# A four-layer gated cross-attention kernel: early context, key and value steps, fp4 weight steps and one eviction put in another order

### What is the reference?

```python
x = x + tanh(g_xattn[0]) * L0_xattn(layernorm(x), ctx)   # l2-normed scores, softmax, tanh and sigmoid gates
x = x + tanh(g_ffn[0])   * L0_ffn(layernorm(x))          # base linear + top-2 of 8 LoRA experts
x = x + tanh(g_xattn[1]) * L1_xattn(layernorm(x), ctx)   # q * decayed running sum of ctx * ctx
x = x + tanh(g_ffn[1])   * L1_ffn(layernorm(x))          # top-2 of 8 experts, 128 -> 512 -> 128, gelu
x = x + tanh(g_xattn[2]) * L2_xattn(layernorm(x), ctx)   # below
x = x + tanh(g_ffn[2])   * L2_ffn(layernorm(x))          # fp4-quantized weights and activations
x = x + tanh(g_xattn[3]) * L3_xattn(layernorm(x), ctx)
x = x + tanh(g_ffn[3])   * L3_ffn(layernorm(x))          # top-2 of 8 experts + shared expert

def L2_xattn(latents, context):                          # 16 heads of 64
    lat = layernorm(latents) * ln_l_w + ln_l_b
    ctx = layernorm(context) * ln_c_w + ln_c_b
    q = lat @ Wq
    k, v = split(ctx @ Wkv)
    attn = softmax(clip(q @ k.T * scale, -11, 11))
    return (attn @ v) @ Wo + bo
```

### Which lines change?

Seven moves in the list and one in an eviction. The transposes of the normed context (`turn_c`) come after both `gates0`, and their low half after the transposes of f0. The key product `k 0` goes from before the gates' combination to just ahead of `k 1`, and the key lows go later by one place or more. The low half of weight piece 5 goes from before the first routing to behind layer 1's routing. The value product `v 1` goes from before the experts to behind them, and `v_low` 1 to 3 go later. Within an expert, both pieces' highs, then the first weight steps, then the pieces' lows are listed. The 30 fp4 weight steps stand in experts 0 to 6 and not in expert 7. For the norm a2, ScalarE evicts one f32 copy, and VectorE makes the f16 high half from it, where ScalarE evicted both before.

```diff
--- before.py
+++ after.py
@@ -115,9 +115,6 @@
 
 
 def order_of_steps():
-    def pieces(a, z):
-        return [(s, i) for i in range(a, z) for s in ("piece", "piece_low")]
-
     def turn(name):
         return [("turn", (name, j)) for j in range(TT)]
 
@@ -140,24 +137,25 @@
     o += [("norm", "c")] + both("leaky") + both("square0") + [("piece", 0), ("piece_low", 0), ("exp_scale", 0)]
     o += [("gates_x", 0), ("bias", 0)] + both("exp0") + both("mix0") + [("bias_low", 0), ("gates_bias", 0), ("norm_end", "c")]
     o += [("gate_tanh", 0), ("rec", 0), ("piece", 1), ("piece", 2), ("piece", 3)] + both("weigh0") + [("piece_low", 1), ("piece_low", 2)]
-    o += both("turn_w0") + [("turn_c", 0)] + both("gates0") + [("turn_c_low", 0), ("piece_low", 3), ("k", 0)]
-
-    o += both("combine0") + [("norm", "f0"), ("piece", 4), ("k_low", 0), ("norm_end", "f0"), ("piece_low", 4)] + turn("f0")
-    o += [("logits0", 0), ("base_x", 0), ("piece", 5), ("piece_low", 5), ("route", "0"), ("lora_scale", 0)] + both("lora") + both("base0")
-
-    o += [("k", 1)] + both("add_base0") + [("norm", "a1"), ("k_low", 1), ("k", 2), ("norm_end", "a1")]
-    o += [("norm", "f1"), ("k_low", 2), ("k", 3), ("norm_end", "f1"), ("v", 0), ("v", 1)] + turn("f1")
-    o += [("k_low", 3), ("v_low", 0), ("logits1", 0), ("v_low", 1), ("route", "1"), ("h", 0), ("h", 1), ("h", 2)]
-
-
-    fill = [pieces(6 + 2 * e, min(8 + 2 * e, len(PIECES))) for e in range(E)]
+    o += both("turn_w0") + both("gates0") + [("turn_c", 0), ("piece_low", 3)]
+
+    o += both("combine0") + [("norm", "f0"), ("piece", 4), ("norm_end", "f0"), ("piece_low", 4)] + turn("f0")
+    o += [("turn_c_low", 0), ("logits0", 0), ("base_x", 0), ("route", "0"), ("piece", 5), ("lora_scale", 0)] + both("lora") + both("base0")
+
+    o += [("k", 0), ("k", 1)] + both("add_base0") + [("norm", "a1"), ("k", 2), ("norm_end", "a1")]
+    o += [("norm", "f1"), ("k_low", 0), ("k", 3), ("norm_end", "f1"), ("v", 0)] + turn("f1")
+    o += [("k_low", 1), ("k_low", 2), ("logits1", 0), ("route", "1"), ("h", 0), ("h", 1), ("h", 2), ("k_low", 3), ("v_low", 0), ("piece_low", 5)]
+
+
+    fill = [range(6 + 2 * e, min(8 + 2 * e, len(PIECES))) for e in range(E)]
+    early = (2, 2, 2, 2, 3, 3, 3, 0)
     for e in range(E):
-        o += [("h", u) for u in (2 * e + 3, 2 * e + 4) if u < NU] + [("o", e)] + fill[e] + weight_ops(2)
-        o += ([("add_o", e - 1)] if e else []) + weight_ops(2)
-
-    o += [("v", 2), ("v", 3), ("k3", 0), ("v3", 0), ("add_o", E - 1)]
-
-    o += [("norm", "a2"), ("v_low", 2), ("norm_end", "a2"), ("v_low", 3)] + turn("a2") + [("k3_low", 0), ("v3_low", 0), ("bq", 0)] + [("q", 0), ("q", 1), ("s", 0), ("e", 0)]
+        o += [("h", u) for u in (2 * e + 3, 2 * e + 4) if u < NU] + [("o", e)] + [("piece", i) for i in fill[e]] + weight_ops(early[e])
+        o += [("piece_low", i) for i in fill[e]] + ([("add_o", e - 1)] if e else []) + weight_ops(early[e] and 2)
+
+    o += [("v", 1), ("v", 2), ("v", 3), ("k3", 0), ("v3", 0), ("add_o", E - 1)]
+
+    o += [("norm", "a2"), ("v_low", 1), ("norm_end", "a2"), ("v_low", 2)] + turn("a2") + [("v_low", 3)] + [("k3_low", 0), ("v3_low", 0), ("bq", 0)] + [("q", 0), ("q", 1), ("s", 0), ("e", 0)]
     for j in range(NJ + 3):
         o += [("q", j + 2)] * (j + 2 < NJ) + [("p", j)] * (j < NJ) + [("s", j + 1), ("e", j + 1)] * (j + 1 < NJ)
         o += [("av", j - 1), ("heads", j - 1)] * (0 <= j - 1 < NJ) + [("turn_o", j - 2)] * (0 <= j - 2 < NJ)
@@ -558,8 +556,7 @@
                     if n == "a2":
 
                         b = until_filled(act, "turn", k)
-                        a.activation(col(QTF, j), b[:, 0:P], ACT.Identity, bias=vec("ln_l_b"), scale=vec("ln_l_w"))
-                        a.activation(col(QTH, j), b[:, 0:P], ACT.Identity, bias=vec("ln_l_b"), scale=vec("ln_l_w"))\
+                        a.activation(col(QTF, j), b[:, 0:P], ACT.Identity, bias=vec("ln_l_b"), scale=vec("ln_l_w"))\
                             .then_inc(EV["qT_high"], 1)
                     elif n == "f1":
                         high(("turn", k), col(QTF, j), "qT_f1")
@@ -843,6 +840,8 @@
                     no = 2 * QT_STEPS.index(n) + j + 1 if n in QT_STEPS else 0
                     if n == "a2":
                         dve.wait_ge(EV["qT_high"], no)
+                        n = mark(V.tensor_copy(col(QTH, j), col(QTF, j)))
+                        after(n)
                         V.tensor_tensor(col(QTL, j), col(QTF, j), col(QTH, j), ALU.subtract).then_inc(EV["qT_low"], 1)
                     elif n != "f1":
                         low(("turn", k), col(QTL, j), col(QTH, j), "qT_low", "qT_high", no)
```

### What does the profiler show before the change?

The page is one execution under the profiler, slowest core; times in us unless marked ns, Lnnn a source line. Parts: engine busy times, 40 slices in busy tenths (PEclk is TensorE's granted clock), DMA queues, the critical chain, the costliest instruction groups (busy, mean ns, idle before and its releaser), DMA issues.

```text
span 149.0 us, 2517 instructions; the slowest of 8 cores (146.6 to 149.1 us)
## 1 busy us (share of the span) xinstructions
PE 102.2 (69%) x851; PEld 74.9 (50%) x851; DVE 107.8 (72%) x356; ACT 76.6 (51%) x188; POOL 20.0 (13%) x41
## 2 busy tenths in 40 slices
PE   0155764596999999994699898882290494629952
PEld 0033423265899999972356676661040382404541
DVE  2567898799247479898568999987859745556682
ACT  3269462164996676316797999930432111414330
POOL 7231001011000000001033543320100001010000
PEclk9999997579999999999758999998555559555699
DMA  4799999990000000000000000000000000000001
GB/s 92 166 281 286 321 322 342 308 325 18 0 0 0 4 0 0 0 0 2 4 0 0 4 0 4 2 4 0 0 0 0 0 2 0 0 0 0 0 4 35
DMA packets 3280, 9.42 MB, mean 63 GB/s; under 512 B 500, under 2 KB 1140, under 8 KB 3268
## 3 DMA queue, kind: packets, MB, share of 16 engines
q1 hardware_dynamic: 3268, 9.26, 20.5%
HBM read 9.13 MB, written 0.13 MB: 62 GB/s over the span
## 4 chain that ended last, share of the span: by engine, by line
DVE 41%; PE 30%; issue 12%; ACT 10%; DMA 3%; POOL 2%; POOLq 0%; SPq 0%; DVEq 0%; ACTq 0%
PE bank L1240 8%; PE bank L1248 6%; PE bank L1138 5%; DVE experts L1004 5%; DVE experts L1000 3%; DMA ctx_turned<-ctx_turned_dram 3%; PE bank L1124 2%; DVE experts L1010 2%; POOL rstd L504 2%; PE bank L1320 2%; PE bank L1126 2%; DVE experts L709 2%; PE bank L1125 2%; DVE x L992 2%; DVE stats L717 1%
## 5 line engine op out<-in xcount | busy, mean ns | idle before, releaser
L1138 PE MATMUL bank<-identity,normed 128*128 128x128 f32 x14 | 4.7, 385 | 20.6 <-DVE normed L839 15.6
L504 POOL TENSOR_TENSOR rstd<-var_eps,minus_half 128x2 f32<-128x2 f32 x8 | 5.6, 695 | 87.4 <-DVE var_eps L820 53.3
L852 DVE TENSOR_TENSOR weights_lo<-weights_stage,weights_hi 128x512 f16<-128x512 f32 (+4 forms) x17 | 9.9, 600 | 9.5 <-ACT weights_hi L536 9.4
L615 ACT ACTIVATE hidden<-bank,vectors 128x256 f32<-128x256 f32 x32 | 13.0, 478 | 6.8 <-PE bank L1240 6.6
L1248 PE MATMUL bank<-experts,hidden 128*128 128x128 f32 x128 | 16.4, 279 | 0.0
L1248 PEld LDWEIGHTS bank<-experts,hidden 128*128 128x128 f32 x128 | 16.0, 192 | 0.5
L1240 PE MATMUL bank<-qT_affine,experts 128*128 128x256 f32 x64 | 15.4, 386 | 0.0
L1138 PE MATMUL bank<-identity,experts 128*128 128x128 f32 x36 | 8.4, 337 | 10.0 <-DVE experts L755 5.7
L527 ACT ACTIVATE experts<-bank 128x256 f16<-128x256 f32 (+3 forms) x24 | 9.5, 405 | 10.0 <-PE bank L1138 9.2
L1138 PEld LDWEIGHTS bank<-identity,normed 128*128 128x128 f32 x14 | 2.2, 157 | 23.5 <-DVE normed L839 10.9
L1240 PEld LDWEIGHTS bank<-qT_affine,experts 128*128 128x128 f32 x64 | 11.6, 190 | 1.4
(11 more groups left out here) (276 smaller groups left out, 296.9 us busy)
## 6 DMA issues: line engine op xcount, KB each, us to landing
experts<-experts_dram SPq DMA_DIRECT2D x8, 512.0 KB, 12.6
weights_stage<-weights_dram SPq DMA_DIRECT2D x2, 640.0 KB, 19.2
weights_stage<-weights_dram SPq DMA_DIRECT2D x2, 512.0 KB, 7.2
weights_stage<-weights_dram SPq DMA_DIRECT2D x1, 580.0 KB, 19.7
fp_weight_rows<-fp_rows_dram SPq DMA_DIRECT2D x1, 576.0 KB, 17.0
weights_stage<-weights_dram SPq DMA_DIRECT2D x1, 424.0 KB, 6.3
weights_stage<-weights_dram SPq DMA_DIRECT2D x1, 320.0 KB, 19.7
bias_rows<-bias_rows_dram SPq DMA_DIRECT2D x1, 131.2 KB
```

The lines of the kernel that those rows point to most:

```text
L615: z = a.activation(HF[:, k % NH, i * T:(i + 1) * T], b[:, i * T:(i + 1) * T], ACT.Gelu, bias=VEC[:, m:m + 1], scale=1.0)
L852: V.tensor_tensor(WL[:, c:c + n], STAGE[:, c:c + n], WH[:, c:c + n], ALU.subtract).then_inc(piece_low, 1)
L1138: i = nc.tensor.transpose(b[0:rows, n * P:(n + 1) * P], src, IDENT[:, :])
```

### What were the times without the change?

| what | value |
|---|---|
| time, median of 3 runs | 150.79 us (150.61 to 151.03) |
| the profiled execution's own time | 150.85 us |
| its span, slowest core (core 7) | 149.0 us |
| spans of the 8 cores | 146.6 to 149.1 us |
| VectorE busy | 107.8 us (72%) |
| TensorE matmul busy | 102.2 us (69%) |
| ScalarE busy | 76.6 us (51%) |
| GpSimd busy | 20.0 us (13%) |
| chain of waits | VectorE 41%, TensorE 30%, issue 12%, ScalarE 10% |

### What happened to the run time?

Faster: a run takes 0.55% less time than it did.

The changed kernel takes 149.82 us (median of 9 runs, 148.93 to 150.57) against 150.81 us of the kernel before (9 runs, 150.54 to 151.28): ratio 0.9945, 95% interval 0.992 to 0.9971, so 0.8 us less by the ratio. Timed again later, 12 runs beside 20 of the kernel before, the ratio was 0.993 (0.9902 to 0.9959); one of the 12 (155.38 us, with the cores of one die at 153.2 to 153.6 us and a granted clock of 0.78 to 0.83, the others at 145.9 to 147.1 us and 0.90 to 0.91) and one of the 20 (151.94 us, 1.7% above the fastest) are left out of the ratio.

What follows compares the result with a forecast made beforehand. A chain led by VectorE's order bounds it up to the experts and behind them, full TensorE between (36 to 66 us). Gains of 0.95 and 0.35 us sum to 1.3: 150.8 - 1.3 = 149.5 us, range 148.5 to 150.6.

Steps and rivals of the forecast that it cites:

- The gates' combination 0.2 us earlier: Before the experts: half a weight piece and the context's low half no longer hold the gates' combination; 0.2 us gained.
- The weight low out of the first routing's way, 0.4 us: Before the experts: the 0.69 us piece leaves, a 0.43 us context low takes its place in mostly idle time; 0.4 us.
- The key low out of x's way, 0.35 us: Before the experts: the key low at 31.47 stands ahead of x at 32.08, its rstd ready at about 31.7; 0.35 us.
- The experts only shift: In the experts, 36 to 66 us, TensorE is full and its work unchanged, so the stretch only shifts.
- Behind the experts about 0.35 us of 1.1 stay: Up to q's low half: 0.7 us from weight steps, some 0.4 from the eviction; added VectorE work leaves about 0.35.
- The attention and all behind it only shift: From the attention on: nothing gained or lost there, the stretch only shifts.
- the sum of 1.3 us: Whole kernel: 0.95 us before the experts plus 0.35 us behind them, taken from 150.8 us.
- The strongest way to not faster: Before the experts: slow key and value products hold the f1 transposes 1.3 us, ending at 150.8; within 0.3% 0.18, slower 0.07.

Runs made afterwards that it cites:

- that second part alone: The kernel before with the 30 fp4 weight steps in seven experts and ahead of the pieces' lows: 149.97 us against 150.46, ratio 0.996.
- the front part alone: The kernel before with the new order up to the experts and the moved value products; weight steps and eviction as before: 150.17 us against 150.46, ratio 0.9982.

### Why was the prediction right, and where a step of it was not?

The forecast was 149.5 us in a range of 148.5 to 150.6, against 149.82 us measured, faster by 0.5% (ratio 0.9945, interval 0.992 to 0.9971). The direction and the main mechanism hold. Two terms were mis-sized, two stretches that were taken to only shift did not, and one risk was in fact at work on some cores. That the sum nearly fits is in part luck, as these errors offset each other.

The main cause of the gain is what it named: work that stood in VectorE's order ahead of the steps that the chain needs. Ahead of the experts, with a weight low, a context low and a key low out of the way, layer 1's feed-forward norm was ready 0.65 us earlier in each of the kernels with the new order there (17.35 instead of 18.00 us after the first weighted context). Behind the experts, with no weight quantization left in the last expert, the last additions ended 0.93 us after the last expert product instead of 1.53. With that second part alone the kernel took 149.97 us against 150.46 (ratio 0.996, interval 0.9942 to 0.9978). With the front part alone, the moved value product included, it took 150.17 against 150.46 (ratio 0.9982, interval 0.9947 to 1.0016), which doesn't show a gain by itself. With both parts and the old eviction it took 149.55 us (ratio 0.9935, interval 0.9918 to 0.9951), 0.4 us less than with the back part alone, though the intervals still touch.

Step by step:

- *The gates' combination 0.2 us earlier.* Held: 0.20 us at the norm behind it.
- *The weight low out of the first routing's way, 0.4 us.* Mis-sized: the routing's gain grew by 0.1 us only, from 0.20 to 0.32. VectorE does not start the routing when its queue is free but when TensorE's logits are done, and after the change it sat idle 0.24 us for them. The prediction priced the step by the length of what was taken away and not by when its other input was ready.
- *The key low out of x's way, 0.35 us.* Held: 0.34 us more.
- *The experts only shift.* Missed: TensorE lost 0.20 us inside the first ten expert products on every core (4.60 us instead of 4.40). The fourth pair of products writes into the PSUM bank that the fourth key low releases, and that low now stood behind the routing. With this low put ahead of the routing the 4.40 came back and the kernel took 149.2 us against 150.46 (ratio 0.9903, interval 0.9882 to 0.9925).
- *Behind the experts about 0.35 us of 1.1 stay.* Too low. The first product of q, layer 2's query, came 5.06 us after the last expert product instead of 5.97, on every core: 0.59 us by the weight steps and 0.32 by the single eviction on ScalarE. q's low half came 6.36 us after it, instead of 6.92 on five cores and 7.22 on the three whose q products ran at TensorE's slow pace, so 0.56 or 0.86 us stayed. The value low that was moved there is what takes some back: with it VectorE is the limit up to q's low half, and in the kernel with the front part alone that stage took 7.27 us on all cores, whatever TensorE's pace. The prediction's own terms don't give its 0.35 either: 0.7 us gained, and 1.08 us of new VectorE work put into 1.0 us of gaps, leave about 0.6. Two of these gaps were VectorE waiting for ScalarE's f16 copies before the change (core 7):

```profile
70.64 0.29 DVE L846 TENSOR_TENSOR qT_lo<-qT_affine,qT_hi 128x128 f16<-128x128 f32 x1 [0.41 <-ACT qT_hi L562]
...
71.34 0.29 DVE L846 TENSOR_TENSOR qT_lo<-qT_affine,qT_hi 128x128 f16<-128x128 f32 x1 [0.40 <-ACT qT_hi L562]
```

- *The attention and all behind it only shift.* Missed on some cores: before, the first exp came 2.00 us after q's low half on all eight cores; with the change 1.49 us on four of the eight in one profile and on all eight in another, because the first score products ran at the upper pace there (a pair of them every 0.11 us, where a pair started every 0.21 before). TensorE sat idle twice ahead of q's products before (1.39 and 1.71 us) and once with the change (1.39), and the granted clock fell to 0.50 between 69 and 73 us on all eight cores before, but with the change on four of them in one profile and on two in another. So up to 0.5 us of the gain at the first exp is TensorE's clock, a term that the prediction put at nothing. That the shorter idle time is the reason was not tested by itself, and it isn't all: with this same single idle time of 1.39 us the clock fell to 0.50 on two to six of the eight cores in four profiles.

For the median core the sum of 1.3 us came out at the first exp: 58.44 to 57.11 us, 1.33 us. But the front gave 0.65 us and not 0.95, the experts took 0.20, the stretch behind them gave 0.56 or 0.86 and not 0.35, and the clock gave up to 0.5. And it is the slowest core that the time counts. In the later timing the median core's span fell from 147.95 to 146.50 us, 1.45 us, and the slowest core's from 148.9 to 147.7, 1.2 us.

*The strongest way to not faster: TensorE at its lower clock holds the f1 transposes by 1.3 us.* This is no all-or-nothing case, as the prediction had it, and the kernel before has it too: on its core 0 the transposes of layer 1's feed-forward norm (f1) started 0.64 us after the norm instead of 0.40. In one profile of the change it happened on three of the eight cores. On the latest of them the f1 transposes started 18.39 us after the first weighted context instead of 17.76, right behind the value product; ScalarE then evicted that product's bank ahead of the transposes', 0.33 us more; and the first expert product came at 19.94 us, on others at 18.98. Before the change the latest core was 0.71 us behind the median (20.34 against 19.63), and with it 0.90 (19.94 against 19.04). With the first value product put behind the transposes the latest core started at 19.40 instead of 20.00 us, but the median core gained nothing (19.19 against 19.15) and the time moved from 149.5 to 149.36 us only, which the intervals (0.9902 to 0.9959 and 0.9876 to 0.995) do not tell apart. That the hold delays single cores is shown; that it explains the difference between the median core's 1.45 us and the slowest core's 1.2 us is likely, and stays open.

The moment at which the products took up the upper pace decides here, and it differs between cores: the last product at the slow pace began 1.71 to 4.91 us after the start of the run of key products, over the 48 cores of the six profiles with all four key products in one run. In the profile of the change the f1 transposes started 0.40 us after the norm on the five cores where it began at 3.41 us or earlier, and 0.62 to 1.04 us after the norm on the three where it began at 4.05 us or later (on two of these three the norm itself was ready at 16.93 us instead of 17.35).

### What carries over to other kernels?

Price work taken out of an engine's queue by the next wait behind it: the gain ends where the following step's other input is ready, 0.1 us here where 0.4 had been counted. When lows are reordered, look up which PSUM bank each of them releases and who fills it next; here a bank released late stalled a saturated TensorE by 0.20 us, far from the edit. Compare a stage core by core before taking a difference of medians: 0.3 us of TensorE's pace on some cores can look like a gain or a loss of the edit. And where the slowest core counts, price a run of products ahead of a chain step at TensorE's slow pace too (here one 256-column product every 0.21 us and not every 0.11); putting the last of them behind that step brought the latest core forward by 0.60 us here, with no gain in time that the runs could show.

### What did the runs show of the hardware?

The moment at which TensorE's products began to start every 0.11 us and no longer every 0.21 differed from core to core within one profile, with the same instructions. In the profile of the front part alone, the run of the 24 key products (256 columns each) begins at 27.62 us on core 7. There the last one that started 0.21 us after the one before it began 1.71 us into the run:

```profile
29.11 0.42 PE L1122 MATMUL bank<-normed_ctxT_hi,weights_lo 128*128 128x256 f16 x1
29.32 0.34 PE L1123 MATMUL bank<-normed_ctxT_lo,weights_hi 128*128 128x256 f16 x1
29.50 0.27 PE L1121 MATMUL bank<-normed_ctxT_hi,weights_hi 128*128 128x256 f16 x1
29.61 0.27 PE L1122 MATMUL bank<-normed_ctxT_hi,weights_lo 128*128 128x256 f16 x1
```

On core 4 of the same profile the run begins at 27.74 us, and that product is its last, 4.91 us in; the value products behind it, of 512 columns, then start 0.27 and 0.21 us apart:

```profile
32.43 0.42 PE L1122 MATMUL bank<-normed_ctxT_hi,weights_lo 128*128 128x256 f16 x1
32.65 0.42 PE L1123 MATMUL bank<-normed_ctxT_lo,weights_hi 128*128 128x256 f16 x1
32.86 0.43 PE L1121 MATMUL bank<-weights_hi,normed_ctxT_hi 128*128 128x512 f16 x1
33.13 0.38 PE L1122 MATMUL bank<-weights_hi,normed_ctxT_lo 128*128 128x512 f16 x1
33.34 0.38 PE L1123 MATMUL bank<-weights_lo,normed_ctxT_hi 128*128 128x512 f16 x1
```

In two stretches of core 0 the granted clock in the profile goes with this in one and not in the other. In the kernel before, the stretch of the first scores there has a granted clock of 0.50; in the change's core 0 it is 1.00. The windows views of 72 to 76 us (columns: window, length, busy time and count of PE, PEld, DVE, ACT and POOL, granted clock, DMA share, GB/s), first before and then after:

```profile
72.00:76.00 4.00, 3.66 (x27) 1.87 (x26) 1.73 (x5) 3.14 (x6) 0.00 (x0) 0.50 0.00 0
```

```profile
72.00:76.00 4.00, 3.03 (x42) 1.73 (x36) 2.06 (x4) 3.99 (x9) 1.16 (x1) 1.00 0.02 4
```

More products ran there in less busy time. But from 28 to 31 us the same core of the change is also listed at 1.00, while its products start 0.21 us apart, the spacing that core 0 of the kernel before has from 28.68 us on at a granted 0.50:

```profile
28.00:31.00 3.00, 3.00 (x16) 2.11 (x14) 2.61 (x13) 1.18 (x2) 0.72 (x1) 1.00 0.99 302
```

Here the two differ, and the spacing of the products is what the times bear out: on this core they held up the f1 transposes, which started 1.04 us after the norm instead of 0.40.
